# Value stage: a fourth buffer of token rows, a deeper order of turns, and hand-written last turns with filling matmuls

## The diff under test

There are now four buffers of token rows (the fourth, `ut_last`, lies where `hi` and `lo` of an earlier stage were), four buffers of slots, and four semaphores. In TensorE's turns a chunk's logits and count come one place later than they did, and the wait of the count is on the turn before. VectorE's stages stand in another order. TensorE's last turns are written by hand: a wait for all gated values, then groups of 12, 4 and 12 filling matmuls between the last logits and counts. `warm` is written out instead of a loop of four: 100 matmuls in place of 14 x 4 ahead of the first rows, without a wait for the placing, and 16 in place of 4 x 4 behind them. GpSimd's scatters are unrolled. SyncE loads the rows of the second step once those of the first have landed.

```diff
...
 BLANK = 12
+UB = 4
 POOL_TILES = 2
...
                                                   ("top", "idx", "pos", "raw_slot", "over_cap"))
-        slot = [sb(f"slot{b}", [P, CT], I32, one) for b in range(3)]
+        slot = [sb(f"slot{b}", [P, CT], I32, one) for b in range(UB)]
         mv = [sb(f"mv{b}", [P, CT, 2], F32, one) for b in range(2)]
...
         sums_scope.close()
-        hi = [sb(f"hi{b}", [P, KC, CHUNK], F32R, one) for b in range(2)]
-        lo = [sb(f"lo{b}", [P, KC, CHUNK], F32R, one) for b in range(2)]
+        roots_scope = ExitStack()
+        hi = [sb(f"hi{b}", [P, KC, CHUNK], F32R, roots_scope) for b in range(2)]
+        lo = [sb(f"lo{b}", [P, KC, CHUNK], F32R, roots_scope) for b in range(2)]
+        roots_scope.close()
+        ut_last = sb("ut_last", [P, CT, ROW], F32, one)
+        sb("roots_gap", [P, 4 * KC * CHUNK - CT * ROW], F32, one)
         work = [sb(f"work{b}", [P, 1024], F32, one) for b in range(4)]
...
         basis_loaded = [sem(f"basis_loaded{b}") for b in range(2)]
-        scattered = [sem(f"scattered{b}") for b in range(3)]
+        scattered = [sem(f"scattered{b}") for b in range(UB)]
         rows_loaded = [sem(f"rows_loaded{b}") for b in range(3)]
...
         PAIRS = E // 2
-        WARM0, WARM1 = 14, 4
+        WARM0, WARM1 = 100, 16
         work_uc = [t[:, :].rearrange("p (u n) -> p u n", u=KC) for t in work]
...
         gate_out = banks[:, 6, 0:CT * E].rearrange("p (t e) -> p t e", e=E)
+        u_rows = [ut[:, CT * b:CT * b + CT, :] for b in range(3)] + [ut_last[:, :, :]]
         MADE, CONSTS, TABLES, CONST_V, ROUTED, PLACED = 11, 2, 4, 7, 8, 6
...
             sp.wait_ge(logits, NCH)
-            for m in range(3):
-                sp.wait_ge(scattered[m], 16 * CT * NCH // 3)
+            for b in range(UB):
+                sp.wait_ge(scattered[b], 16 * CT * len(range(b, NCH, UB)))
...
             load_rows(0, 0)
+            sp.wait_ge(rows_loaded[0], 16)
             load_rows(1, 1)
...
                     pool.indirect_dma_start(
-                        out=slot_rows[:, :], out_offset=bass.IndirectOffsetOnAxis(slot[m % 3][:, j:j + 1], 0),
-                        in_=ut[:, m % 3 * CT + j, :], in_offset=None, bounds_check=SLOTS - 1, oob_is_err=False,
-                    ).then_inc(scattered[m % 3], 16)
-
-            pipeline(pool, NCH, 6, [(5, scatter)])
+                        out=slot_rows[:, :], out_offset=bass.IndirectOffsetOnAxis(slot[m % UB][:, j:j + 1], 0),
+                        in_=u_rows[m % UB][:, j, :], in_offset=None, bounds_check=SLOTS - 1, oob_is_err=False,
+                    ).then_inc(scattered[m % UB], 16)
+
+            unrolled(NCH, 12, [(5, scatter)])
...
                 hold(act, shift2_done, k + 1, held)
-                if past(k, 3):
-                    hold(act, scattered[m % 3], over(3) * (16 * CT), held)
-                normalise(k, m % 2, lambda j: ut[:, m % 3 * CT + j, 0:C], range(CT)).then_inc(u_ready, 1)
+                if past(k, UB):
+                    hold(act, scattered[m % UB], over(UB) * (16 * CT), held)
+                normalise(k, m % 2, lambda j: u_rows[m % UB][:, j, 0:C], range(CT)).then_inc(u_ready, 1)
...
-            unrolled(NCH, 6, [(3, u_normalised), (3, keep_u), (3, first_w1), (2, x1_deviation)])
+            unrolled(NCH, 12, [(3, u_normalised), (3, keep_u), (3, first_w1), (2, x1_deviation)])
...
             def logits_of(m):
-                return ut[:, m % 3 * CT:m % 3 * CT + CT, C:NO]
+                return u_rows[m % UB][:, :, C:NO]
...
             def place_3(k, m, over):
-                mine = ut[:, m % 3 * CT:m % 3 * CT + CT, NO:ROW]
+                mine = u_rows[m % UB][:, :, NO:ROW]
                 dve.tensor_copy(mine.bitcast(I32), tok_no[:, bass.ds(k * CT, CT)].unsqueeze(2)).then_inc(placed, 1)
                 dve.wait_ge(placed, k * PLACED + 4)
-                dve.scalar_tensor_tensor(slot[m % 3][:, :], raw_slot[:, :], -1.0, over_cap[:, :], ALU.add, ALU.add
+                dve.scalar_tensor_tensor(slot[m % UB][:, :], raw_slot[:, :], -1.0, over_cap[:, :], ALU.add, ALU.add
                                          ).then_inc(placed, 1)
...
-            unrolled(NCH, 6, [(5, place_0), (3, x1_inverse), (5, place_1), (3, x1_offset), (5, place_2),
-                                   (5, place_3), (5, first_w1),
-                                   (2, gate_value), (4, route_0), (2, residual), (4, first_units), (4, route_1),
-                                   (2, x1_sums), (4, route_2), (2, x1_sum(1)), (4, route_3),
-                                   (2, x1_sum(2)), (4, route_4), (2, x1_sum(3)), (4, route_5), (2, x1_gather),
-                                   (4, route_6), (4, route_7)])
+            unrolled(NCH, 12, [(3, x1_inverse), (3, x1_offset), (2, gate_value), (2, residual), (5, place_0),
+                               (2, x1_sums), (5, place_1), (2, x1_sum(1)), (4, route_0), (5, place_2),
+                               (4, first_units), (4, route_1), (2, x1_sum(2)), (4, route_2), (5, place_3),
+                               (4, route_3), (2, x1_sum(3)), (4, route_4), (2, x1_gather), (4, route_5),
+                               (4, route_6), (4, route_7), (5, first_w1)])
...
                     pe.wait_ge(u_kept, k)
-                to_planar(4, lambda j: ut[:, m % 3 * CT + j, 0:C]).then_inc(u_turned, 1)
+                to_planar(4, lambda j: u_rows[m % UB][:, j, 0:C]).then_inc(u_turned, 1)
...
-            unrolled(NCH, 6, [(1, value_first), (3, turn_u), (1, value_last), (4, count), (3, gate_logits)])
+            def warm(times):
+                for _ in range(times):
+                    pe.matmul(banks[:, 0, 0:2 * P], one_half[:, 0:P], one_half[:, :], start=True, stop=True)
+
+            def turns(first, last):
+                for s in range(first, last):
+                    for lag, stage in ((1, value_first), (5, count), (4, gate_logits), (3, turn_u), (1, value_last)):
+                        if 0 <= s - lag < NCH:
+                            stage(s - lag, (s - lag) % 12, None)
+
+            one_half = ident[:, :].bitcast(BF16)
+            turns(0, NCH + 1)
+            pe.wait_ge(gated, NCH)
+            turns(NCH + 1, NCH + 2)
+            warm(12)
+            count(NCH - 3, (NCH - 3) % 12, None)
+            gate_logits(NCH - 2, (NCH - 2) % 12, None)
+            turn_u(NCH - 1, (NCH - 1) % 12, None)
+            warm(4)
+            count(NCH - 2, (NCH - 2) % 12, None)
+            gate_logits(NCH - 1, (NCH - 1) % 12, None)
+            warm(12)
+            count(NCH - 1, (NCH - 1) % 12, None)
...
-            def warm(times):
-
-                with pe.Fori(0, times):
-                    for _ in range(4):
-                        pe.matmul(banks[:, 7, 0:2 * P], one_half[:, 0:P], one_half[:, :], start=True, stop=True)
-
-            one_half = ident[:, :].bitcast(BF16)
-            pe.wait_ge(placed, PLACED * NCH)
             warm(WARM0)
...
```

## The program it belongs to

```python
# x: (1, 256, 96, 96), 9216 pixels of 256 channels; 8 experts, 256 -> 1024 -> 256
def _L0_conv_ref(fuse, Wq, bq, Wk, bk, Wv, bv):
    ...                                   # FFT filter and query give a mask
    fuse_Value = _conv1x1(fuse, Wv, bv)   # the value stage: 256 x 256 on every pixel
    return fuse_Value + fuse_Value * mask
def _L0_ffn_ref(h, gate_w, gate_b, w1, b1, w2, b2):
    ...
    logits = x @ gate_w + gate_b
    probs = softmax(logits); idx = argmax(probs)
    one_hot = jax.nn.one_hot(idx, E)
    pos = (cumsum(one_hot, axis=0) * one_hot).sum(-1) - 1     # order of arrival at the expert
    kept = pos < C
    buf = zeros((E, C, D)).at[idx, pos_safe].set(x, mode='drop')
    hmid = relu(einsum('ecd,edf->ecf', buf, w1) + b1)
    ybuf = einsum('ecf,efd->ecd', hmid, w2) + b2
    return ybuf[idx, pos_g] * (prb * kept)[:, None]
x = x + _L0_conv_ref(_ln_c(x), ...)
t = to_tokens(x)
t = t + _L0_ffn_ref(_ln_t(t), ...)
```

## The kernel as it stood

| | before |
|---|---|
| time, median of 3 runs | 956.56 us (955.69 to 956.76) |
| the profiled execution's own time | 956.91 us |
| its span | 955.1 us |
| TensorE (PE) busy | 845.8 us (89%) |
| VectorE (DVE) busy | 696.1 us (73%) |
| ScalarE (ACT) busy | 607.1 us (64%) |
| GpSimd (POOL) busy | 275.6 us (29%) |

### Profiler output for the unedited kernel

One profiled execution on the slowest core, in us unless ns is written; L12 is line 12 of the kernel. 1 busy time (PEld: TensorE's weight loads), 2 busy tenths in 40 slices (PEclk: granted clock), 3 DMA queues, 4 the chain that ended last, 5 costly groups with the idle time before them and its releaser, 6 DMA issues.

```text
span 955.1 us, 15111 instructions
## 1 busy us (share of the span) xinstructions
PE 845.8 (89%) x4958; PEld 562.9 (59%) x4958; DVE 696.1 (73%) x1577; ACT 607.1 (64%) x926; POOL 275.6 (29%) x294
## 2 busy tenths in 40 slices
PE   5655769999999987999999999999999999999375
PEld 4544638888888975555555555555555555554154
DVE  5997858988888872577777877777778777755553
ACT  5887846643444551687786776877867768766133
POOL 3335037540656553011112222111222221111300
PEclk9885969999999966999999999999999999999665
DMA  6459965500332115223123042231231421000299
GB/s 189 133 171 222 237 161 201 184 5 12 113 112 77 62 45 143 76 72 94 22 87 100 11 136 69 69 103 22 87 108 32 134 72 43 6 1 21 65 384 343
DMA packets 58533, 100.90 MB, mean 106 GB/s; under 512 B 6422, under 2 KB 37194, under 8 KB 58344
## 3 DMA queue, kind: packets, MB, share of 16 engines
q1 hardware_dynamic: 38936, 50.91, 17.9%
q0 software_dynamic: 13664, 38.93, 14.2%
q10 hardware_dynamic: 5872, 10.29, 2.8%
HBM read 51.76 MB, written 53.47 MB: 110 GB/s over the span
## 4 chain that ended last, share of the span: by engine, by line
PE 71%; DMA 6%; DVE 6%; issue 4%; ACT 3%; POOL 2%; ACTq 0%; DVEq 0%; POOLq 0%; SPq 0%
PE banks L1376 24%; PE banks L1393 24%; PE banks L1337 5%; PE banks L1276 3%; DMA out_dram<-planar 3%; PE banks L1406 2%; PE banks L1360 2%; PE banks L1329 2%; PE banks L1203 2%; PE banks L1211 2%; DVE hi L884 2%; DMA slot_rows<-ut,slot 2%; POOL slot_rows L506 1%; PE banks L1268 1%; ACT ut L567 1%
## 5 line engine op out<-in xcount | busy, mean ns | idle before, releaser
L1376 PE MATMUL banks<-x_hl,w_hl 128*128 128x480 f16 x1152 | 264.7, 366 | 0.0
L1393 PE MATMUL banks<-h_hl,w_hl 128*128 128x480 f16 x1152 | 264.2, 366 | 0.5 <-DVE y L1126 0.5
L517 POOL DMA_INDIRECT token_y<-y_rows,number x96 | 107.1, 1116 | 424.2 <-DVE y_rows L1144 402.4
L1117 DVE TENSOR_TENSOR h_hl<-h,h_hl 128x480 f16<-128x480 f32 x192 | 125.7, 655 | 132.8 <-ACT h L671 128.5
L670 ACT ACTIVATE h_hl<-banks,b_here,units 128x480 f16<-128x480 f32 x192 | 144.2, 751 | 122.2 <-PE banks L1376 120.0
L1393 PEld LDWEIGHTS banks<-h_hl,w_hl 128*128 128x128 f16 x1152 | 112.6, 98 | 121.4 <-issue 1.5
L1376 PEld LDWEIGHTS banks<-x_hl,w_hl 128*128 128x128 f16 x1152 | 112.9, 98 | 105.6 <-issue 0.4
L671 ACT ACTIVATE h<-banks,b_here,units 128x480 f32<-128x480 f32 x192 | 142.9, 744 | 0.0
L506 POOL DMA_INDIRECT slot_rows<-ut,slot x72 | 79.5, 1104 | 82.9 <-DVE slot L1007 66.4
L1337 PE MATMUL banks<-wv,fc 128*128 128x256 f32 x288 | 75.9, 393 | 0.0
L1203 PE MATMUL banks<-ident,work 128*128 128x128 f32 x288 | 46.5, 315 | 20.9 <-DMA work<-in_x 8.0
(11 more groups left out here) (157 smaller groups left out, 1378.4 us busy)
## 6 DMA issues: line engine op xcount, KB each, us to landing
w_raw<-in_w SPq DMA_DIRECT2D x16, 1024.0 KB, 6.0
slot_rows<-ut POOLq DMA_DIRECT2D x8, 1590.0 KB, 25.9
rows<-slot_rows SPq DMA_DIRECT2D x24, 496.9 KB, 6.9
work<-in_x SPq DMA_DIRECT2D x18, 512.0 KB, 3.7
token_y<-ut POOLq DMA_DIRECT2D x6, 1536.0 KB, 7.1
y_in<-token_y SPq DMA_DIRECT2D x18, 512.0 KB, 12.4
out_dram<-planar ACTq DMA_DIRECT2D x18, 512.0 KB, 6.2
ut<-in_inv SPq DMA_DIRECT2D x18, 96.0 KB, 2.0
```

The source lines that it names most:

```text
L517: pool.indirect_dma_start(out=token_y[:, :], out_offset=bass.IndirectOffsetOnAxis(number[m % PAIR][:, j:j + 1], 0), in_=y_rows[m % 2][:, j ...
L1117: dve.tensor_tensor(part[:, 1, :], h32[f % 2][:, :], part[:, 0, :], ALU.subtract).then_inc(h_lo, 1)
L1376: last = pe.matmul(o, w1_hl[b][:, wp, u, f * P:(f + 1) * P], x_hl[m % 2][:, xp, u, :], start=n == 0, stop=n == 5)
L1393: last = pe.matmul(banks[:, 3 + u, 0:STEP], w2_hl[b][:, wp, f, u * P:(u + 1) * P], part[:, hp, :], start=f == 0 and wp + hp == 0, stop=f = ...
```

## A guess before measuring

It took TensorE's busy time in the value stage and the serial chain behind the last value matmuls as the bounds. Gains of 3 + 2.5 + 1.5 + 1 = 8 us off 956.56 gave 948.5, rounded to 949 us, range 942.5 to 955.

## On the chip

Run time stayed within half a per cent, down by 0.33%.

The changed kernel takes 953.11 us (median of 7 runs, 951.82 to 953.72), the kernel before beside it 956.17 us (7 runs). The ratio is 0.9967 with a 95% interval of 0.9955 to 0.9979: 3.1 us faster, between 2.0 and 4.3. The forecast was 949 us, a gain of 7.5.

The account below looks back on a forecast made before the run.

Parts of the forecast that it names:

- The step on the buffers: Value stage: four buffers remove ScalarE's 30.4 us of scatter waits, but TensorE hides nearly all; 3 us gained.
- The step that failed: Behind the last value matmuls: late gates and last turning at full clock, about 4 us, less give-backs, net 2.5 us.
- The clock part: Behind the last value matmuls: fillers and one turn more distance bring late gates and last turning to full clock, about 4 us.
- The load of the first rows: Before the experts: loading the first rows alone cuts their 4.62 us to about 3, gaining 1.5 us.
- The clock at the turning of the rows: Turning of the first rows: longer filling may keep the clock up, sparing about 1 us of 3.41 us of fillers behind.
- The sum: Whole kernel: 3 + 2.5 + 1.5 + 1 = 8 us off 956.56, so 948.5 us, rounded up to 949.
- The strongest way to a slower kernel: Ahead of first rows: hundred fillers at half clock, 21 us, end some 8 us after rows land; about 960 us.

## Afterwards

### Why the direction was right and the size was not

Two comparisons are drawn on below: the first pair (before 956.17 us, changed 953.11) and a later session in which the kernel before (963.03 us), the fourth buffer alone and the whole change ran on one chip.

**The main cause.** The kernel got faster because of the fourth buffer of token rows, and of nothing else that the runs can show. With the buffer alone, in the old order and with the old last turns, the kernel took 957.62 us where the whole change took 958.53 and the kernel before 963.03. In the traces the buffer takes 6 us off the stretch from the first value matmul to the first expert matmul (165.1 to 159.0 in that session), the whole change about 5 (165.1 to 160.2 there, 164.9 to 159.8 in the first pair). The new order, the fillers, the hand-written turns and the single load together add nothing to it that can be measured. Of these only the hand-written turns with their wait and 28 fillers were taken out on their own; the new order, the hundred fillers and the single load were always in together. With three buffers in the new order the kernel took 1001.94 us beside 958.05 for the kernel before: the new order needs the fourth buffer more than the old one does.

**Three buffers fell short by about two microseconds a turn.** One turn in the kernel before (timeline: start us, us, engine, line): the slots of a chunk are written, the last of its four scatters is issued, ScalarE's shift for the chunk that wants the same buffer is there, and ScalarE can begin to fill it:

```profile
...
288.69 0.16 DVE L1007 SCALAR_TENSOR_TENSOR slot<-raw_slot,over_cap 128x4 int32<-128x4 f32 x1
...
294.28 0.98 POOL L506 DMA_INDIRECT slot_rows<-ut,slot  x1 [0.30 <-issue]
...
295.51 0.15 DVE L763 SCALAR_TENSOR_TENSOR shift<-mv,rstd 128x4 f32<-128x4 f32 x1
...
297.81 2.08 ACT L567 ACTIVATE ut<-xt,shift,rstd 128x256 f32<-128x256 f32 x4 [3.37 <-DMA slot_rows<-ut,slot]
...
```

The shift is ready at 295.7 and the filling begins at 297.8. From the slots to the filling it is 9.0 us here (288.8 to 297.8), in a later turn 7.9 (320.0 to 327.9), and a turn of the stage takes 7.0 us (126.5 us for 18 chunks). ScalarE fills a chunk's buffer at place 3 of the turns and GpSimd empties it at place 5, so of a ring of three one turn is left for scattering and landing. Four scatters in a row are the larger part of that, the landing is the rest; for the scatters between 316 and 340 us of the kernel before:

```profile
...
DMA to landing us min/median/max: 2.4/2.6/4.2
```

The Trainium skill, "DMA: Bandwidth & Descriptors", section "Anatomy of one DMA — SWDGE (gpsimd) path", puts the fixed part of such a transfer at about 2.0 us, most of it the confirmation that the last byte has landed. The trace has 2.4 us at the least and 2.6 in the median from issue to landing, somewhat above that figure; what this time consists of no run here shows. ScalarE's wait for landed scatters came to 28.6 us over 11 waits in the last session, and TensorE waited 4.6 us for normalised tiles. With the buffer alone ScalarE has no such wait left, TensorE waits 1.5 us in the stage, and its idle time there falls from 4.7 us to 1.8.

**The step on the buffers** held that TensorE hides nearly all of ScalarE's wait: of 4.5 us of idle time and two or three us of dips in the clock it counted 3 us for the stage. The stage got 6.6 us shorter in the first pair and 5.3 in the last: 3 us less idle time in both, and 3.6 and 2.1 us less busy time. The mechanism was right and the term too small, by a factor of about two.

**The step that failed** is the one behind the last value matmul: "Net 2.5 us" of gain, from late gate groups and turnings at full clock. It came to a loss of 1.5 us in the first pair (38.4 to 39.9 us from the last value matmul to the first expert matmul) and 0.4 in the last (38.5 to 38.9); in a further session the stretch took 41.2 us, behind a stage of only 118.4. The split between the two stretches moves with where a stretch at half clock falls: there the first group of gates behind the stage took 3.23 us, in the first pair 1.77. Their sum stays within 159.6 to 160.2. The clock part was right for the gates: the last two groups fell from 3.4 to 1.8 us in the first pair. Of the about 4 us counted for the clock, 1.9 reached the last chunk's slots (21.2 to 19.3 us behind the last value matmul), and none the scatters.

But the deeper order makes each chunk's slots later within the stage. Those of the fourth chunk from the end are written 5.9 us behind the last value matmul (341.4 - 335.5), before 1.8 us (343.4 - 341.6), and 1.8 us with the buffer alone. So GpSimd is one chunk behind: in the first pair, at the last value matmul, it has just begun the first of twenty scatters (335.42), where sixteen were left in the kernel before. From 347.88 us on it waits for no slots any more and sets the end: twelve scatters, 1.38 us apart on average, to 363.1. In the kernel before it still waited 1.80 us for the last chunk's slots, and with the buffer alone 1.75. The prediction named GpSimd's queue but counted it as a deduction from the gain of the chain, when it took the place of the chain.

The traces of three runs show it. Leaving out the four scatters of the last chunk but one brought the first expert matmul to 37.4 us behind the last value matmul in the changed kernel, and from 38.4 to 38.1 in the old one. Taking out the fillers and the wait for the gated values put the gates back to 3.4 us and did not move the last scatter: 147.6 us from the first value matmul, 147.5 to 148.1 with them. The same stretch is 152.8 us in the kernel before and 146.7 with the buffer alone. The times are less sharp: the changed kernel took 954.49 us without the four scatters and 955.63 with plain last turns, both in one session, and their ranges of runs overlap. (The wait for the gated values, which the prediction gives to VectorE, is TensorE's.)

**The load of the first rows** was to fall from 4.62 to about 3 us, alone in the queues. It took 4.53 us in the first pair, 4.4 to 4.8 us in all six profiles that load it alone, and 4.6 to 4.8 in the five that load both at once: about 0.1 us won, not 1.5. The second load had not been what it waited for.

**The clock at the turning of the rows** was to give 1 us. The hundred fillers ended at 364.6 us and the rows landed at 370.5; after 6.0 us of idle time the turning ran at half clock as before (1.86 us), and from the landing to the first expert matmul it was 4.9 us where it had been 5.0 (4.3 in the last session). In the runs with plain last turns and without the four scatters, the fillers ended 3.7 and 2.6 us ahead of the turning, and it took 1.36 and 1.14 us; but in the kernel before, with 3.7 us of idle time, it took 1.86. No run varied the number of fillers alone.

**The sum** in the first pair: stage -6.6, behind it +1.5, the stages ahead +0.5, experts -0.4, last stage +1.0, together -4.0 between the two spans. The first two belong to the change; the last three are within what such profiles differ by anyway. The forecast was -3 and -5. That the kernel is clearly faster at all owes something to luck: with the 3 us counted for the stage, the measured loss behind it would have left 1.5. The forecast also takes off what is given back twice, once in "Net 2.5" and again in rounding 948.5 up to 949.

**What stays open.** Whether the buffer alone is the faster kernel: its traces say by 1 us, the intervals of the two ratios overlap. And how much of the stage's shorter busy time the buffer causes, and how much is where a stretch at half clock happened to fall: the whole change took 118.4 us for the stage in a profile without one and 121.3 in one granted 0.97.

The strongest way to a slower kernel, the hundred fillers at half clock holding up the rows, did not come about: they took 12.2 us and ended 5.9 us before the rows landed. At half clock (0.213 us each) they would from the same start, 352.4 us, have ended at 373.7, an estimate, 3.2 us behind the landing and not 8.

### What to carry to other kernels

By this case a ring of buffers is long enough when the time that one is held, landing included, is well below the ring's length in turns: compare the time a buffer is held behind its placing (here 7.9 to 9.0 us) with the turn (7.0 us, the one turn of three that was left for it), not the wait of the engine that fills it with the idle time of the busiest engine. Before a chain at the end of a stage is made shorter, count the work that the engine behind it still has in its queue at that point: a deeper order of turns leaves one more chunk to it. A hand-tuned end is worth a run with the plain one beside it.

### What the runs showed of the hardware

The granted clock fell to half for a few microseconds while TensorE was busy without a gap. In the changed kernel (stretch in us; length and busy us of TensorE's matmuls, its weight loads, VectorE, ScalarE, GpSimd, with the number of instructions; granted clock, DMA share, GB/s), where every 8 us stretch from 231 us on shows 8.00 us of matmuls:

```profile
...
295.00:303.00 8.00, 8.00 (x60) 7.47 (x59) 7.54 (x32) 3.40 (x6) 4.91 (x5) 1.00 0.24 85
303.00:311.00 8.00, 8.00 (x45) 7.21 (x45) 7.02 (x33) 3.40 (x6) 3.42 (x4) 0.79 0.18 65
311.00:319.00 8.00, 8.00 (x60) 7.47 (x60) 7.14 (x30) 3.40 (x6) 4.50 (x5) 1.00 0.20 73
...
```

In the stretch from 303 us the four value matmuls of a tile took 1.71 us in place of 0.86, for about 3.5 us with the turning ahead of them. Three profiles of this stage in the new order with four buffers have no such stretch at all (no value matmul there takes over 0.383 us, against 0.634). No run here shows what brings it about.

The same kernel differs between sessions by more than this change is worth: 956.2, 963.1, 958.1 and 963.0 us for the kernel before. In the profiles the difference lies ahead of the value stage (215.1 us in the first pair, 221.1 in the last session), most of it in one place: the early stage's last matmul of line 1245 starts at 123.6 and 123.1 us, the next stage's first of line 1276 at 139.1 and 144.2; the value stage, the way to the experts and the experts agree within 0.2 us.
